# Preparation in a new order with six clock-keeping products per pair, and new slots for the main loop

**Profiler page.** How to read it: one execution, slowest core, us unless ns; L and a number is a source line. 1 busy time by engine, 2 the same in 40 slices (tenths; PEclk the granted TensorE clock), 3 DMA queues, 4 the chain that set the end, 5 groups by cost and what they waited for, 6 DMA issues and landing times.

```text
span 1332.1 us, 76946 instructions
## 1 busy us (share of the span) xinstructions
PE 1147.2 (86%) x35149; PEld 755.9 (57%) x35149; DVE 622.1 (47%) x2423; ACT 664.8 (50%) x2211; POOL 402.6 (30%) x1104
## 2 busy tenths in 40 slices
PE   5888787899998898989898988898988888977787
PEld 3455465656565656566656665656565656643333
DVE  5765623445454445454545454545454545343332
ACT  2566665555555555555555554555555545422211
POOL 4622124323333333332323232333333332222100
PEclk9888868999999999999999999999999999985999
DMA  6200000000000000000000000000000000000000
GB/s 179 80 1 1 2 6 3 12 6 15 6 15 6 15 6 15 5 15 4 17 4 16 4 16 4 16 4 17 4 16 4 16 4 10 10 9 8 5 9 6
DMA packets 16186, 19.79 MB, mean 15 GB/s; under 512 B 3570, under 2 KB 14962, under 8 KB 15860
## 3 DMA queue, kind: packets, MB, share of 16 engines
q1 hardware_dynamic: 13824, 12.59, 3.3%
q10 hardware_dynamic: 2036, 2.27, 0.6%
HBM read 10.66 MB, written 2.10 MB: 10 GB/s over the span
## 4 chain that ended last, share of the span: by engine, by line
PE 60%; DVE 16%; ACT 11%; issue 7%; POOL 4%; DMA 0%; ACTq 0%; DVEq 0%; POOLq 0%
PE bank L1532 28%; DVE bank L1204 10%; PE bank L1443 7%; PE bank L1421 7%; PE bank L1459 7%; ACT hist L862 7%; PE bank L1305 2%; PE bank L1274 2%; DVE work L1213 1%; PE bank L1286 1%; PE bank L1280 1%; PE bank L1521 1%; POOL scal L425 1%; PE bank L1548 1%; ACT xp_buf L782 1%
## 5 line engine op out<-in xcount | busy, mean ns | idle before, releaser
L1532 PE MATMUL bank<-wh,hist 128*16 128x64 f32 x16384 | 440.8, 225 | 119.4 <-ACT hist L862 101.5
L1204 DVE STREAM_TRANSPOSE bank<-bank 128x64 f32<-128x64 f32 x1024 | 271.3, 265 | 564.6 <-PE bank L1532 560.9
L1532 PEld LDWEIGHTS bank<-wh,hist 128*16 128x16 f32 x16384 | 260.1, 97 | 341.3 <-ACT hist L862 317.5
L862 ACT ACTIVATE hist<-bank 128x4 f32<-128x4 f32 x1024 | 178.3, 174 | 551.2 <-DVE bank L1204 548.8
L782 ACT ACTIVATE xp_buf<-bank 128x512 f32<-128x512 f32 x480 | 283.5, 593 | 7.2 <-PE bank L1459 7.1
L1459 PE MATMUL bank<-qT,kT 96*128 96x64 bf16 x3840 | 199.2, 196 | 11.2 <-ACT xp_buf L782 3.8
L1443 PE MATMUL bank<-xp_buf,vals 128*17 128x64 f32 x7680 | 196.8, 223 | 8.7 <-issue 4.9
L1459 PEld LDWEIGHTS bank<-qT,kT 96*128 96x128 bf16 x3840 | 142.0, 99 | 71.4 <-ACT xp_buf L782 21.2
L1421 PE MATMUL bank<-wf,work 128*32 128x256 f32 x2048 | 160.6, 386 | 0.5 <-issue 0.5
L1443 PEld LDWEIGHTS bank<-xp_buf,vals 128*17 128x17 f32 x7680 | 141.7, 99 | 17.0 <-issue 10.6
L1286 PE MATMUL bank<-ident_bf 128*128 128x128 bf16 (+3 forms) x617 | 144.9, 281 | 0.0
(11 more groups left out here) (226 smaller groups left out, 1230.5 us busy)
## 6 DMA issues: line engine op xcount, KB each, us to landing
wf<-in_L_cond_w_f_dram SPq DMA_DIRECT2D x2, 1024.0 KB, 6.2
work<-in_x_dram SPq DMA_DIRECT2D x32, 64.0 KB, 2.2
work<-work SPq DMA_DIRECT2D x16, 128.0 KB, 2.1
out_dram<-work SPq DMA_DIRECT2D x64, 32.0 KB, 1.6
xp_buf<-in_x_dram SPq DMA_DIRECT2D x2, 768.0 KB, 16.2
wf<-in_L_cond_w_ada_dram ACTq DMA_DIRECT2D x2, 512.0 KB
xp_buf<-in_x_dram SPq DMA_DIRECT2D x2, 256.0 KB, 4.0
wf<-in_L_cond_w_ada_dram ACTq DMA_DIRECT2D x2, 256.0 KB
```

The source lines that it names most:

```text
L862: a.activation(hist[:, :, ROWS * (t + 1):ROWS * (t + 1) + B], z[:, 64:128].rearrange("p (c r) -> p c r", c=2)[:, :, B * m:B * m + B], ACT. ...
L1204: v.transpose(z[:, 64:128], z[:, 0:64]).then_inc(s["tr_v"], 1)
L1532: mm = t_.matmul(z[32 * j:32 * j + ROWS, 0:64], hist[:, c, base:base + ROWS], wh[:, c, 64 * j:64 * j + 64], start=False, stop=(c == 1 and ...
```

**Starting point.**

| what | before |
|---|---|
| median of 3 runs | 1335.07 us (1334.02 to 1347.42) |
| profiled execution, own time | 1334.03 us |
| its span, granted TensorE clock | 1332.1 us, 0.955 |
| busy PE / PEld | 1147.2 us (86%) / 755.9 us |
| busy DVE / ACT / POOL | 622.1 / 664.8 / 402.6 us |
| chain that ended last | PE 60%, DVE 16%, ACT 11%, issue 7%, POOL 4% |

**Reference program.**

```python
# layer 0: 16 heads of 16, D = 256, FF = 1024; logmap0/expmap0 at every step
xn = layer_norm(logmap0(x)); xm = expmap0(xn * (1 + sc_msa) + sh_msa)
q, k, v = (_to_heads(plin(xm, w, b)) for w, b in (q, k, v weights))
attn = softmax(einsum('bhqd,bhkd->bhqk', qt, kt) / sqrt(16))
out_h = expmap0(einsum('bhqk,bhkd->bhqd', attn, vt))
attn_out = plin(_from_heads(out_h), w_o, b_o)
x = mobius_add(x, expmap0(g_msa * logmap0(attn_out)))
xn = layer_norm(logmap0(x)); xm = expmap0(xn * (1 + sc_mlp) + sh_mlp)
ff = plin(plin(xm, w_f1, b_f1), w_f2, b_f2)
x = mobius_add(x, expmap0(g_mlp * logmap0(ff)))
# layer 1, for t = 0 .. 1023:
h = tanh(x[:, t] @ Wx + b + h @ Wh)
```

**Patch.** In the preparation, `PREP_FILL` goes from 14 products of 512 columns to 6, the chunks of tile 0 start at pair 2, its query at pair 1, and norms and projections of the next pair now stand ahead of the chunk; the turns of pair `m + 2` are woven between the stack turns of pair `m`. In the loop, the slots of scores, exponentials and outputs move; the exponentials go to three buffers in turn, where there were two; `O_TURN` and `O_SQUARE` move from slots 0 and 1 of `post` to 60, 62 and 63 of `att`; `XO` is one slot later; the store's two additions and the four operations of the logarithm's first guess are split over two slots each; 27 slots have a fill of 128 columns, where 25 had one; the lead has one fill of 384 columns, where it had four.

```diff
-PREP_FILL = 14
+PREP_FILL = 6
-CHUNKS = {3: (0, 1), 4: (2, 3), 5: (4,), 6: (5,), 7: (6,)}
+CHUNKS = {2: (0,), 3: (1,), 4: (2, 3), 5: (4,), 6: (5,), 7: (6,)}
-O_TURN = [0, 1]
-O_SQUARE = 1
-HEADS = [2, 3, 6, 7, 8, 9, 10]
+O_TURN = (60, 62)
+O_SQUARE = 63
+HEADS = (2, 3, 4, 7, 8, 9, 10)
-LOG_GUESS = 29
+LOG_GUESS = (29, 30)
-XO = [68, 69]
+XO = (69, 70)
-STORE = [52, 8]
+STORE = (52, 53, 8, 9)
-UNIT_AT = (-3, -2, -1, 2, 3, 4, 5, 6, 8, 9, 10, 14, 15, 17, 18, 19, 21, 22, 24, 25, 27, 28, 29, 30, 32, 33, 34, 35,
-      36, 38, 48, 49)
-EXP_AT = (-2, 0, 1, 3, 4, 5, 6, 7, 9, 10, 12, 16, 17, 18, 20, 21, 22, 23, 26, 27, 28, 29, 30, 31, 33, 34, 35, 37, 38,
-      41, 50, 53)
+UNIT_AT = (-3, -1, 0, 1, 2, 3, 4, 5, 6, 8, 9, 10, 14, 15, 17, 18, 19, 21, 22, 24, 25, 27, 28, 29, 30, 31, 32, 33, 34,
+      35, 36, 38)
+EXP_AT = (-2, 0, 1, 2, 3, 4, 5, 6, 7, 9, 10, 12, 16, 17, 18, 20, 21, 22, 23, 26, 27, 28, 29, 30, 31, 32, 33, 34, 35,
+      37, 38, 41)
...
-EARLY_FILL = (4, 14, 25, 48)
+EARLY_FILL = (25,)
...
-        probs = xp_buf[:].rearrange("p (g j n) -> p g j n", g=2, j=QUAD)
+        spare_buf = sb("spare_buf", [P, 8 * D])
+        y1st = spare_buf[:, 0:4 * D]
+        probs = tuple(buf.rearrange("p (j n) -> p j n", j=QUAD)
+                      for buf in (xp_buf[:, 0:8 * D], xp_buf[:, 8 * D:16 * D], spare_buf[:]))
...
             def prepare(m, left):
 
-                def between(part):
-                    if left and part == 0:
-                        norms(m + 1)
-                    if left:
-                        project(m + 1, part)
-
                 if m:
-                    stacks(m - 1, 1)
-                chunks = CHUNKS.get(m, ())
-                for kc in chunks:
-                    first_chunk(kc, between if kc == chunks[0] else lambda part: None)
-                if not chunks:
-                    between(0)
-                    between(1)
-                if m == 0:
-                    pe.wait_ge(s["qw_v"], 2)
-                    modulation()
+                    for half in range(2):
+                        stacks(m - 1, 1, half)
+                if left:
+                    norms(m + 1)
+                    for e in range(2):
+                        project(m + 1, e)
+                ks = [(kc, u) for kc in CHUNKS.get(m, ()) for u in range(4)]
+                for k in ks[0:2]:
+                    first_scores(*k)
                 if left:
                     pe.wait_ge(s["ss2_a"], m + 2)
                     for _ in range(PREP_FILL):
                         fill(t_bank, 0, 4, True)
-                if left == 2 and m > 0:
-                    turns(m + 2)
-                stacks(m, 0)
+                for half in range(2):
+                    stacks(m, 0, half)
+                    if left == 2:
+                        turns(m + 2, half)
                 if m == 0:
-                    turns(2)
-                if m == 2:
+                    pe.wait_ge(s["qw_v"], 2)
+                    modulation()
+                if m == 1:
                     for at in QT:
                         att(0, at)
+                for n, k in enumerate(ks):
+                    first_outputs(*k)
+                    if n + 2 < len(ks):
+                        first_scores(*ks[n + 2])
```

More of the change, by code:

```diff
@@ L90, in parts @@
         post(n + 2, t + LEAD - TOK)
-Q1 = [-12, -11]
+Q1 = (-12, -11)
 QR = -10
@@ L97 @@
 Q3 = -8
-QT = [-6, -5]
-QE = [-5, -4]
-QE_V = [-4, -3]
+QT = (-6, -5)
+QE = (-5, -4)
+QE_V = (-4, -3)
 O_COPY = 58
-O_TURN = [0, 1]
-O_SQUARE = 1
-HEADS = [2, 3, 6, 7, 8, 9, 10]
+O_TURN = (60, 62)
+O_SQUARE = 63
+HEADS = (2, 3, 4, 7, 8, 9, 10)
 Z_TURN = 11
 Z_COPY = 11
-WO = [12, 13]
+WO = (12, 13)
 X_SQUARE = 13
@@ L117 @@
 BN = 26
-LOG_GUESS = 29
+LOG_GUESS = (29, 30)
 LOG_TANH = 30
-LOG_FIX = [31, 32]
+LOG_FIX = (31, 32)
 NORM = 36
-T2 = [37, 38]
+T2 = (37, 38)
 T2_TURN = 39
@@ L125 @@
 T2_COPY = 39
[L126 to L131, removed]
+F1 = (40, 41, 42, 43, 44, 45, 46, 47)
+Y1 = (44, 48)
+Y1_SQUARE = (45, 49)
+Y1_TURN = (45, 48, 48, 48, 49, 49, 50, 51)
+Y1_COPY = (48, 51)
+F2 = (50, 51, 52, 53, 54, 55, 56, 57)
 Y2 = 58
@@ L137 @@
 MOB2_TANH = 65
-XO = [68, 69]
+XO = (69, 70)
 XO_TURN = 71
 XO_COPY = 71
-Q_PE = [20, 23]
+Q_PE = (20, 23)
 Q_BIAS = 24
@@ L145 @@
 Q_FACTOR = 36
-Q_SCALE = [41, 42]
+Q_SCALE = (41, 42)
 G_HEADS = 8
@@ L273, in build @@
         t1sq = t1sq.rearrange("p (e c t) -> p e c t", e=2, c=DC)
-        y = tuple(buf.rearrange("p (e n) -> p e n", e=2) for buf in (y0, y1st[:]))
+        y = tuple(buf.rearrange("p (e n) -> p e n", e=2) for buf in (y0, y1st))
         bns = y[0][:, 0, 0:6 * TILES].rearrange("p (i n) -> p i n", n=6)
@@ L627, in logs, with normal @@
                 a.activation(scal[:, 6, o:o + n], scal[:, 5, o:o + n], ACT.Tanh).then_inc(s["st_a"], 1)
-            def normal(m):
-                if m == 2:
+            def normal(m, e):
+                if m == 2 and e == 0:
                     act.wait_ge(s["st_g"], 4)
[L633 to L637, removed]
+                i = 2 * m + e
+                wait(act, s["t1_pe"], i - 1)
+                a.activation(xn[:, e, :], x_all[:, i, :], ACT.Identity, bias=beta_all[:, i:i + 1],
+                             scale=alpha_all[:, i:i + 1]).then_inc(s["xn_a"], 1)
             def modulated(m):
@@ L688, in first_exp, with stacked @@
                 a.activation(probs0[:, u % 2, :], s_bank[u % 2][:, :], ACT.Exp).then_inc(s["p_a"], 1)
+            def stacked(m, e, part):
+                src, a0, a1, ready, done = ((kf, 0, 3, "f_v", "k1_a"), (rest, 3, 5, "r1_v", "k2_a"))[part]
+                act.wait_ge(s[ready], 2 * m + e + 1)
+                if part == 0:
+                    wait(act, s["kst_pe"], 4 * m + 2 * e - 2)
+                v_h = src[e][:].rearrange("p (h o d) -> p h o d", h=H, o=1)
+                a.activation(stack[e][:, :, a0:a1, :], v_h.broadcast_to([P, H, a1 - a0, HD]), ACT.Copy)\
+                    .then_inc(s[done], 1)
             def prepare(m, left):
@@ L697, in prepare @@
                     query(1, Q_SQUARE)
-                chunks = CHUNKS.get(m, ())
-                for kc in chunks:
[L700 to L706, removed]
-                    sums(m + 1)
-                if left == 2 and m > 0:
-                    normal(m + 2)
@@ L710, in prepare @@
-                if m == 2:
+                stacked(m, 0, 0)
+                if left:
+                    sums(m + 1)
+                stacked(m, 1, 0)
+                stacked(m, 0, 1)
+                if left == 2:
+                    normal(m + 2, 0)
+                stacked(m, 1, 1)
+                if left == 2:
+                    normal(m + 2, 1)
+                if m == 1:
                     for at in sorted(set(Q1)):
                         att(0, at)
+                ks = [(kc, u) for kc in CHUNKS.get(m, ()) for u in range(4)]
@@ L714, in prepare @@
                 for e in range(2):
[L715 to L719, removed]
-                    att(0, Q2)
[L721 to L725, removed]
@@ L726, in prepare @@
-                if left:
-                    for e in range(2):
-                        squares(m + 1, e)
-                if m == 0:
-                    normal(2)
-                if m == 2:
+                    if left:
+                        squares(m + 1, e)
+                    if ks:
+                        first_exp(*ks[e])
+                if m == 1:
+                    att(0, Q2)
+                kev(m, 0)
+                if m == 1:
                     for at in QE:
                         att(0, at)
-                kev(m, 0)
+                for kc, u in ks[2:]:
+                    first_exp(kc, u)
@@ L736, in _ @@
             logs(0, 0, FIRST)
             act.wait_ge(s["st_g"], 2)
-            normal(0)
+            for e in range(2):
+                normal(0, e)
             act.wait_ge(s["modT_v"], 2)
@@ L741, in _ @@
             norms(0)
-            normal(1)
+            for e in range(2):
+                normal(1, e)
             sums(0)
@@ L747, in _, with o_square @@
             logs(1, FIRST, TILES - FIRST)
+            def o_square(i):
+                act.wait_ge(s["to_pe"], i + 1)
+                to = a_bank[:].rearrange("p (h r) -> p h r", h=H)
+                a.activation(junk_a[:, 0:D].rearrange("p (h d) -> p h d", h=H), to[:, :, 0:HD], ACT.Square)\
+                    .then_inc(s["osq_a"], 1)
             def o_copy(i):
@@ L776, in att @@
                     o_copy(i)
+                if l == O_SQUARE:
+                    o_square(i)
                 for u in EXPS.get(l, ()):
@@ L780, in att @@
                     if j == 0:
[L781 to L782 removed]
+                        wait(act, s["pv_pe"], 8 * i + gb - 2)
+                    a.activation(probs[(8 * i + gb) % 3][:, j, :], s_bank[u % 2][:, :], ACT.Exp).then_inc(s["p_a"], 1)
             def post(i, L):
@@ L787, in post @@
                     o_copy(0)
[L788 to L792, removed]
```

(144 more changed lines are left out.)

23 lines of the change are left out of this document (7 added, 16 removed).

**Predicted.** The recurrence's 1,024 serial steps were taken to bound the kernel from about 242 us on, TensorE the preparation's pairs with chunks. Main loop 13 us less, preparation 5 us less: 1335 - 13 - 5 = 1317 us, range 1297 to 1334.

**Outcome.** Change in run time: -3.9%.

| what | before | after |
|---|---|---|
| median of 4 runs | 1337.45 us | 1285.93 us (1285.33 to 1290.78) |
| ratio of the times | 1 | 0.961, 95% interval 0.955 to 0.967 |
| profiled execution, its span | 1334.03 us, 1332.1 us | 1286.3 us, 1284.5 us |
| first recurrent transpose starts | 240.1 us | 212.6 us |
| first transpose to the last of the 1,024 | 1087.6 us | 1067.5 us |

A forecast was written before the change was run, and what follows sets the result against it.

The forecast's parts named there:

- TensorE is the tightest engine of the preparation: Preparation, pairs with a chunk: TensorE, busy over 80% of the 19.1 us, was taken as the tightest engine.
- eight fewer save 5 us net: Preparation: fills cost 0.22 us each; eight fewer save 1.8 us per pair, 7 us over four pairs, counted as 5 us.
- nothing from the new order of the preparation: Preparation: only the earlier query of tile 0 was weighed, as helping little because VectorE's chain bounds pairs without a chunk.
- one slot more for XO gives 10 us: Main loop, where VectorE waits at XO for GpSimd's chain: one slot more gives back 16 x 0.6 = 10 us.
- the rest of the slots nets only 3 us: Main loop: split store and guess and earlier heads gain, packed attention and outputs overload TensorE's slots; 3 us net.
- splitting the store: Main loop: splitting store and guess, with the earlier turn of the heads, takes away some tenths of a us more per tile.
- fewer fills let the clock drop to its lower level: Preparation and lead: some 60 us of products run a third slower (20 us), giving 1350 us; slower had chance 0.11.

**Why the prediction was wrong.**

Two times are used here, both read from profiled executions: the start, when the first recurrent transpose begins, and the loop, from that transpose to the last of the 1,024.

**The main cause.** The kernel became 51.5 us faster, and 27.5 us of that lie in the preparation (start at 212.6 us, before at 240.1 us), where the attention chunk of tile 0 was moved behind the transposes ("turns") that start the next pair. Before, it stood ahead of them on TensorE, and its exponentials ahead of the stack copies on ScalarE. So each pair waited in series: the exponentials for their scores, 19.6 us in three pairs; behind them the copies; and VectorE for the copies, 20.4 us. With the chunk alone put back into its old place, and the six fills left, the start came 33 us later (245.5 against 212.6 us) and the kernel took 1313.8 us; three pairs with the same work took 55.2 us instead of 38.4 us. That run moved the order of TensorE and of ScalarE together, so which of the two weighs more stays open. The other 20 us come from the loop's slots.

**Predicted: TensorE is the tightest engine of the preparation, the fills stand in its chain, eight fewer save 5 us net.** This is the step that failed, in its diagnosis and in its size. In the kernel before with six fills instead of fourteen and XO (below) one slot later, the start stayed where it was: 241.9 us, against 240.1 and 241.6 us in two profiles with fourteen fills in the old order. TensorE's busy share of over 80% held fills and products at half clock, and was no proof of a bound. The bound was the ring of TensorE, ScalarE and VectorE from one pair to the next. It could be read from the waits of the stretch, and the run with the chunk put back confirms it. Only in the new order, where the ring is short and TensorE is busy for 35.7 of 38.4 us, do the fills cost what they last: fourteen instead of six made each pair with a chunk 1.7 us longer, and the start 4 to 7 us later.

**Predicted: nothing from the new order of the preparation**, only that the earlier query of tile 0 helps little. It was the largest term, 27 us. A pair with one chunk fell from 19.1 us to 11.8 us. The Trainium skill, "TensorE: Matmul & The Clock Gate", section "Architectural detail: the array is 16× 32×32, not 1× 128×128", says that ScalarE's and VectorE's queues are strictly first in, first out. The trace agrees: in a pair of the run with the chunk put back the first exponential waited 5.70 us for its scores, the stack copies began only behind the last exponential, and VectorE had by then waited 9.64 us.

**Predicted: one slot more for XO gives 10 us.** XO is the operation at which VectorE waits for GpSimd's result, once per tile. This step was right in mechanism, and measured 7.3 us in the old loop, where it was the loop's only change (1080.3 us, before 1087.6 us): the wait had made one step per tile 0.52 us longer, and that was gone.

**Predicted: the rest of the slots nets only 3 us, since packing overloads TensorE.** A gain, but wrong in reason and size. The rest is worth 13 to 20 us (a loop of 1060.4 to 1067.5 us in four profiles, where XO alone gives 1080.3 us). On balance the new tables do not overload slots; they even them out. The gaps behind nine slots in which several groups of outputs stand or have just stood (12, 13, 20 to 24, 44, 45) lost 1.15 us per tile before and 0.29 us after, which over 16 tiles is 14 us. With the old tables alone in the new kernel they lost 1.16 us. The gain of some tenths of a microsecond per tile that the prediction expected from splitting the store shows in the traces: the step behind slot 8 lost 0.23 us before, 0.05 us with the old tables in the new kernel, and nothing after, which is some 3 us in all. The split alone was not tried.

**Feared: fewer fills let the clock drop to its lower level.** The clock did fall more in the old order, but that is at most half of why eight fills fewer per pair brought nothing there. The mean granted clock ahead of the recurrence went from 0.85 to 0.83, and of the 14 us of fills taken out about 7 came back as slower products; the other 7 us of TensorE's time were freed, and the start still did not come earlier. In the new kernel the clock is 0.86, and 1.00 in the pairs with chunks (0.88 before). With the chunk put back into its old place it is 0.91 there, with the same fills. That points to the shorter waits as what kept the clock up.

**The terms are not independent.** In the new loop XO put back alone cost 24.5 us, not 7.3 us. The heads' work has moved into the slot where XO then waits, and behind the longer gap the clock fell in 11 of the first 13 tiles, where the new kernel has no such fall. The old tables alone cost 24.7 us. These two losses together are more than the loop gained, so they must not be added as shares of it.

**What to carry to other kernels.**

When a software pipeline runs over several in-order queues, look in each stretch for the edge with the longest waits, and ask what stands behind the waiting instruction in its queue: work that can wait belongs behind what starts the next round. A high busy share of one engine does not make it the bound; take some of its work away, or read who waits for whom. In a slot schedule every overfull slot costs by itself, however empty its neighbours are, and a constant found in one schedule must be looked for again in the next: the same slot for one operation cost 7.3 us in the old loop and 24.5 us in the new one.

**What the runs showed of the hardware.**

That the clock can fall behind a single longer step was not expected. With XO put back one slot, the step in which VectorE waits is 1.41 us longer in each of the first 13 tiles. In the 3.7 us around it TensorE was busy for 2.20 us and its clock was still 1.00; in 11 of the 13 tiles the clock then fell to half, in one of them to 0.54 as the mean of the next 3.4 us, although TensorE was then busy for 3.35 us. In the same slots of the new kernel, busy for 3.47 of 3.8 us, it stayed at 1.00. But the longer step does not decide it alone: in the 2 other tiles TensorE was busy for the same 2.20 us and the clock stayed at 1.00. What parts them from the 11 is open.

These two tiles also give the price of a fall. The six steps behind the longer one lost 1.03 to 1.19 us where the clock fell for some 3.4 us, and 0.01 us where it did not. The recurrence's own eight products per step go from 0.42 to 0.63 us at half clock (seen in the run with the old tables), and the work between them is slower too.

The two levels in the trace's record of the clock are full and half speed, with nothing between in any of the eight profiles. The Trainium skill, "TensorE: Matmul & The Clock Gate", section "What's actually happening", gives them as 2.4 and 1.2 GHz. The trace agrees in their ratio, 1.00 to 0.50.

The second surprise is how little fills may do. Of the same products, eight per pair cost 1.7 us each pair where TensorE was busy nearly all the time, and nothing where it often waited.
